# A new prologue for an attention and feed-forward kernel: the first unit's own inverse root, a cubic step, identity matmuls moved, rows handed over by halves

### What is the reference?

```python
xn = _layernorm(x)                                   # over the last axis
qkv = xn @ Wqkv.T + bqkv                             # q, k, v of 16 heads
q = rms_norm(q, qn_w);  k = rms_norm(k, kn_w)        # per head, over 8 columns
attn = softmax(q @ k.T / sqrt(8))
s = (attn @ v) @ Wproj.T + bproj
h = silu(xn @ (w_gate / 127).T) * (xn @ (w_up / 127).T)
g = silu(h @ (w_down / 127).T)
out = x + s * g
```

### What does the change do?

- Layer norm: unit 0's inverse root is taken alone, with four columns, ahead of the sums of unit 1. Unit 1's root is computed in turn with the bound of the weights, operation by operation, and GpSimd normalises unit 1.
- Inverse root everywhere: the guess is one operation instead of two, and one cubic step (four operations) and one Newton step (three) stand in place of three Newton steps (nine). The argument is scaled by 64/9.
- TensorE: nine identity matmuls come first; the first unit's bias, transposes and qkv stand ahead of the columns and of the second unit's; four identity matmuls and one more stand around the first turns; the six behind the first scores are gone. The first rows are turned in the banks of second_qkv.
- ScalarE issues six DMAs instead of twelve, with wqkv second; the others go to SyncE's queue. GpSimd converts the feed-forward weights instead of ScalarE.
- The rows of k are handed over by halves, and the sum of squares of unit 1's q moves from step 1 to step 2.

```diff
--- before.py
+++ after.py
@@ -62,6 +62,7 @@
 SCORE_SCALE = HD ** -0.5
 SAFE_BOUND = 60.0
 RSQRT_MAGIC = 1597463007.0
+ROOT_SCALE = 64.0 / 9.0
 
 
 PIECES = {"gate": T, "up": T, "kD": 1, "kT": 1, "qT": 1, "proj": T, "qkv": 3, "down": HC * T}
@@ -131,7 +132,7 @@
                   + spread("up", 2, (1, 2, 1), 18) + spread("down", 0, (2, 1, 2, 2, 0, 2, 1, 2), 21),
                   3, (8, 13, 16), y_gate=6)
 LAST_TANH_Y_GROUP, LAST_G2_STEP = 60, 30
-Q1_STEPS = {1: (0,), 2: (1, 2), 6: (3,), 8: (4,)}
+Q1_STEPS = {2: (0, 1), 3: (2,), 6: (3,), 8: (4,)}
 X2_STATS_STEP, X2_NORM_STEP, X2_TURN = 3, 17, (17, 18, 19, 21)
 RMS2_STEPS = {0: (0,), 2: (1,), 3: (2,), 4: (3,), 5: (4,)}
 
...
@@ -384,9 +389,20 @@
 
         @block.sync
         def _(sp):
-            for u in range(UNITS):
-                sp.dma_start(x_all[:, u * T:(u + 1) * T, :], x_v[:, u * T:(u + 1) * T, :]).then_inc(
-                    x_first[u] if u < 2 else x_rest, 16)
+            def load_x(u, landed):
+
+                sp.dma_start(x_all[:, u * T:(u + 1) * T, :], x_v[:, u * T:(u + 1) * T, :]).then_inc(landed, 16)
+
+            for u in range(2):
+                load_x(u, x_first[u])
+            sp.dma_start(w_int[:, 0, :], w_gateT).then_inc(ffn_loaded, 16)
+            sp.dma_start(w_int[:, 1, :], w_upT).then_inc(ffn_loaded, 16)
+            sp.dma_start(w_int[:, 2, :], w_downT).then_inc(ffn_loaded, 16)
+            for u in range(2, UNITS):
+                load_x(u, x_rest)
+            sp.dma_start(bqkv_b[:], bqkv.partition_broadcast(P)).then_inc(rest_loaded, 16)
+            sp.dma_start(wproj[:], WprojT).then_inc(rest_loaded, 16)
+            sp.dma_start(bproj_b[:], bproj.partition_broadcast(P)).then_inc(rest_loaded, 16)
             sp.sem_inc(out_stored, 16)
             def store_k(u):
 
@@ -529,11 +545,19 @@
                 some = norm_4[0:1, n, :].rearrange("p (j d x) -> p j d x", j=QUAD, d=HD)
                 src = norm_rows[0:1, m, :].unsqueeze(1).unsqueeze(3).broadcast_to([1, QUAD, HD, PARTS * PARTS])
                 nc.gpsimd.tensor_copy(some, src).then_inc(norm_4_set, 1)
+            pool.wait_ge(ln_ready, 1)
+            for t in range(T, 2 * T):
+                nc.gpsimd.tensor_scalar(xn_of(1)[:, t - T, :], x_all[:, t, :], mv[:, t, 0:1], ln_r[:, t:t + 1],
+                                        ALU.subtract, ALU.mult).then_inc(xn_second, 1)
             pool.wait_ge(columns_ready, 1)
             nc.gpsimd.tensor_scalar(signed[:], columns[:, 2:4], 2.0, -1.0, ALU.mult, ALU.add).then_inc(lower_ready, 1)
             nc.gpsimd.tensor_tensor(lower[:], columns[:, 0:2], columns[:, 2:4], ALU.mult).then_inc(lower_ready, 1)
             pool.wait_ge(lower_ready, 2)
             nc.gpsimd.tensor_tensor(signed[:], signed[:], columns[:, 0:2], ALU.mult).then_inc(lower_ready, 1)
+            pool.wait_ge(lower_ready, 3)
+            pool.wait_ge(bound_ready, 1)
+            for q_column in (signed[:, 1:2], lower[:, 1:2]):
+                nc.gpsimd.tensor_tensor(q_column, q_column, shrink[:, 1:2], ALU.mult).then_inc(lower_ready, 1)
 
             def square(u, tiles, jobs):
                 ws = workspaces[u % 2]
@@ -589,6 +613,9 @@
             for t in range(T, KT):
                 move = copy_v(0, 0, t)
             move.then_inc(v_loaded[0], 1)
+            pool.wait_ge(ffn_loaded, FFN_DMAS * 16)
+            for m in range(3):
+                nc.gpsimd.tensor_copy(w_ffn[:, m, :], w_int[:, m, :]).then_inc(w_ready, 1)
             for q in range(1, QUADS):
                 for t in range(KT):
                     move = copy_v(0, q, t)
...
@@ -730,52 +757,62 @@
 
                 nc.tensor.matmul(bank[:, 0:3 * D], ones_row[:], bias_row, start=True, stop=False)
 
+            keep_warm(9, first_qkv[T - 1])
             pe.wait_ge(row_set, 1)
             pe.wait_ge(bias_loaded, 16)
+            for t in range(T - 1):
+                bias(first_qkv[t])
             for t in range(T):
-                bias(first_qkv[t])
-            bias(second_qkv[0])
-            bias(second_qkv[1])
-            pe.wait_ge(norm_4_set, 4)
-            for n in range(4):
-                last = nc.tensor.matmul(misc[:, n:n + 1], norm_4[0:1, n, :], ones_row[0:1, 0:1], start=True, stop=True)
-            last.then_inc(columns_filled, 1)
-            for u in range(2):
-                bank = (heads_o[:], misc_ap)[u]
-                if u == 1:
-                    pe.wait_ge(columns_ready, 1)
-                for t in range(T):
-                    pe.wait_ge(xn_ready, u * T + t + 1)
-                    last = nc.tensor.transpose(bank[:, t * P:(t + 1) * P], xn_of(u)[:, t, :], ident[:])
-                last.then_inc(xT_filled, 1)
+                pe.wait_ge(xn_ready, t + 1)
+                last = nc.tensor.transpose(heads_o[:, t * P:(t + 1) * P], xn_of(0)[:, t, :], ident[:])
+            last.then_inc(xT_filled, 1)
+            bias(first_qkv[T - 1])
             pe.wait_ge(w_loaded, W_DMAS * 16)
             pe.wait_ge(xT_copied, 1)
             for t in range(T):
                 qkv(0, t, first_qkv[t], start=False).then_inc(qkv0_filled, 1)
+            pe.wait_ge(norm_4_set, 4)
+            for n in range(4):
+                last = nc.tensor.matmul(second_qkv[1][:, n:n + 1], norm_4[0:1, n, :], ones_row[0:1, 0:1],
+                                        start=True, stop=True)
+            last.then_inc(columns_filled, 1)
+            bias(second_qkv[0])
+            bias(second_qkv[2])
+            for t in range(T):
+                pe.wait_ge(xn_second, t + 1)
+                last = nc.tensor.transpose(misc[:, t * P:(t + 1) * P], xn_of(1)[:, t, :], ident[:])
+            last.then_inc(xT_filled, 1)
+            pe.wait_ge(columns_ready, 1)
+            bias(second_qkv[1])
             pe.wait_ge(xT_copied, 2)
             for t in range(T):
-                if t > 1:
+                if t == T - 1:
                     bias(second_qkv[t])
                 qkv(1, t, second_qkv[t], start=False).then_inc(qkv1_filled, 1)
             pe.wait_ge(qk0_ready, T)
             pe.wait_ge(qkv0_taken, T)
             keep_warm(4, first_qkv[2])
             pe.wait_ge(rows_ready, 1)
-            turn_rows(y[:], first_qkv[0]).then_inc(turned, 1)
+            pe.wait_ge(qkv1_taken, 2)
+            turn_rows(y[:], second_qkv[0]).then_inc(turned, 1)
             pe.wait_ge(rows_ready, 2)
-            turn_rows(tanh_y[:], first_qkv[1]).then_inc(turned, 1)
+            turn_rows(tanh_y[:], second_qkv[1]).then_inc(turned, 1)
+            keep_warm(4, first_qkv[2])
             pe.wait_ge(qkv1_taken, T)
             pe.wait_ge(kn_ready, 1)
             pe.wait_ge(qn_ready, 1)
             turn(0, 1, heads_o[:]).then_inc(turned, 1)
             turn(0, 0, misc_ap).then_inc(turned, 1)
+            keep_warm(1, first_qkv[2])
+
+            ROWS_OF_STEP = {0: 2, 1: 3, T: 4, T + 2: 5}
 
             def score_step(n, i):
 
                 q, t = n // KT, n % KT
                 if i == 0 and q == 0:
-                    if t in (0, T):
-                        pe.wait_ge(first_rows, 2 if t == 0 else 3)
+                    if n in ROWS_OF_STEP:
+                        pe.wait_ge(first_rows, ROWS_OF_STEP[n])
                 elif t == 0:
                     pe.wait_ge(kq_loaded[q], kq_landed(q, i))
                 elif t == T and i % 2 == 0:
@@ -820,7 +857,6 @@
                         piece_of(name, arg, piece, i, jobs)
 
             score_step(0, 0)
-            keep_warm(6, banks[:, 4, :])
             run_bodies(body)
             weigh_v(STEPS - 1, UNITS - 1)
             keep_warm(8, banks[:, 4, :])
@@ -835,17 +871,11 @@
         def _(act):
 
             act.dma_start(bias_row, bqkv).then_inc(bias_loaded, 16)
+            act.dma_start(wqkv[:], WqkvT).then_inc(w_loaded, 16)
             act.dma_start(norm_rows[:, 0, :], qn_w[0, 0:HD].partition_broadcast(P)).then_inc(norm_loaded, 16)
             act.dma_start(norm_rows[:, 1, :], kn_w[0, 0:HD].partition_broadcast(P)).then_inc(norm_loaded, 16)
-            act.dma_start(wqkv[:], WqkvT).then_inc(w_loaded, 16)
             act.dma_start(norm_w[:, 0:1], qn_w.rearrange("a p -> p a")).then_inc(w_loaded, 16)
             act.dma_start(norm_w[:, 1:2], kn_w.rearrange("a p -> p a")).then_inc(w_loaded, 16)
-            act.dma_start(bqkv_b[:], bqkv.partition_broadcast(P)).then_inc(ffn_loaded, 16)
-            act.dma_start(w_int[:, 0, :], w_gateT).then_inc(ffn_loaded, 16)
-            act.dma_start(w_int[:, 1, :], w_upT).then_inc(ffn_loaded, 16)
-            act.dma_start(w_int[:, 2, :], w_downT).then_inc(ffn_loaded, 16)
-            act.dma_start(wproj[:], WprojT).then_inc(ffn_loaded, 16)
-            act.dma_start(bproj_b[:], bproj.partition_broadcast(P)).then_inc(ffn_loaded, 16)
 
             def run_general():
                 with act.Fori(0, UNITS) as u:
@@ -897,23 +927,27 @@
                 nc.scalar.activation(workspaces[0].parts[:, m, 0, :].bitcast(F32R), bank, ACT.Identity,
```

(140 more changed lines are left out.)

### Where does the old version spend its time?

One profiled execution on the slowest core, in us unless ns is written; L12 is line 12 of the kernel. 1 busy time (PEld: TensorE's weight loads), 2 busy tenths in 40 slices (PEclk: granted clock), 3 DMA queues, 4 the chain that ended last, 5 costly groups with the idle time before them and its releaser, 6 DMA issues.

```text
span 527.5 us, 15496 instructions
## 1 busy us (share of the span) xinstructions
PE 503.4 (95%) x6300; PEld 187.6 (36%) x6300; DVE 324.5 (62%) x912; ACT 498.8 (95%) x573; POOL 60.4 (11%) x181
## 2 busy tenths in 40 slices
PE   8889999989999999999999999999999899998995
PEld 5444433334334333343334432343323232332332
DVE  5787765788887668685778668665544541223214
ACT  1679999989999999999999999999999999999993
POOL 4220001020500110010501101010300000000000
PEclk9989999999999999999999999999999999999999
DMA  8057300020623302105041210304133210000000
GB/s 232 13 175 247 122 1 23 22 81 3 220 81 123 121 22 80 43 21 162 18 165 62 101 42 21 102 2 140 42 121 122 101 41 22 22 1 21 2 1 22
DMA packets 27611, 39.10 MB, mean 74 GB/s; under 512 B 2449, under 2 KB 11538, under 8 KB 27538
## 3 DMA queue, kind: packets, MB, share of 16 engines
q1 hardware_dynamic: 25952, 36.97, 21.2%
q10 hardware_dynamic: 1586, 1.13, 0.7%
HBM read 19.21 MB, written 18.87 MB: 72 GB/s over the span
## 4 chain that ended last, share of the span: by engine, by line
ACT 52%; issue 34%; PE 8%; DVE 4%; DVEq 1%; ACTq 1%; DMA 0%
ACT probs L931 50%; PE heads_o L804 2%; PE scores L731 2%; ACT tanh_gate L862 1%; PE scores L787 1%; PE misc L633 1%; ACT tanh_y L866 1%; PE scores L638 1%; PE misc L619 1%; ACTq L930 0%; DVE rs_t L952 0%; DVE rs_y L954 0%; DVE rs_t L950 0%; PE misc L741 0%; DMA joined_x<-in_bqkv 0%
## 5 line engine op out<-in xcount | busy, mean ns | idle before, releaser
L931 ACT ACTIVATE probs<-scores 128x1024 f32<-128x1024 f32 x512 | 476.4, 1095 | 3.5 <-PE scores L787 3.2
L804 PE MATMUL heads_o<-probs,v_ring 128*32 128x512 f32 x2048 | 270.1, 599 | 10.9 <-ACT probs L931 7.3
L787 PE MATMUL scores<-q_ring,k_ring 32*128 32x512 f32 x1024 | 129.9, 496 | 3.4 <-ACT probs L931 1.7
L787 PEld LDWEIGHTS scores<-q_ring,k_ring 32*128 32x128 f32 x1024 | 49.3, 181 | 217.8 <-ACT probs L931 176.6
L633 PE MATMUL misc<-xT_ring,w_ffn 128*32 128x128 f32 x1536 | 64.3, 279 | 0.2 <-DVE gate L1144 0.2
L804 PEld LDWEIGHTS heads_o<-probs,v_ring 128*32 128x32 f32 x2048 | 47.0, 108 | 46.0 <-ACT probs L931 32.0
L633 PEld LDWEIGHTS misc<-xT_ring,w_ffn 128*32 128x32 f32 x1536 | 35.3, 109 | 26.7 <-issue 26.0
L1169 DVE STREAM_TRANSPOSE heads_t<-heads_o 128x512 f32<-128x512 f32 x32 | 22.9, 717 | 34.5 <-PE heads_o L804 34.4
L1144 DVE SCALAR_TENSOR_TENSOR gate<-tanh_gate,misc 128x512 f32<-128x512 f32 x24 | 16.5, 688 | 30.9 <-PE misc L633 30.6
L633 PE MATMUL misc<-w_ffn,gate 128*32 128x128 f32 x768 | 34.7, 281 | 0.0
L1142 DVE TENSOR_SCALAR gate<-misc 128x512 f32<-128x512 f32 x24 | 16.6, 692 | 24.1 <-PE misc L633 23.8
(11 more groups left out here) (141 smaller groups left out, 296.7 us busy)
## 6 DMA issues: line engine op xcount, KB each, us to landing
q_ring<-q_rows SPq DMA_DIRECT2D x31, 256.0 KB, 3.0
k_ring<-k_rows SPq DMA_DIRECT2D x30, 256.0 KB, 3.4
k_rows<-a_parts SPq DMA_DIRECT2D x8, 512.0 KB, 3.8
q_rows<-a_parts SPq DMA_DIRECT2D x8, 512.0 KB, 3.9
k_rows<-b_parts SPq DMA_DIRECT2D x8, 512.0 KB, 3.6
q_rows<-b_parts SPq DMA_DIRECT2D x8, 512.0 KB, 4.1
x_all<-in_x SPq DMA_DIRECT2D x8, 256.0 KB, 6.7
out<-joined_x SPq DMA_DIRECT2D x7, 256.0 KB, 2.3
```

The costliest lines, as they stand in the source:

```text
L787: last = nc.tensor.matmul(scores[:, (g + j // 2) % SRING, j % 2, :], k_ring[rows, q, t * P:(t + 1) * P].bitcast(F32R), q_ring[rows, q, :]. ...
L804: last = nc.tensor.matmul(heads_o[j * VW:(j + 1) * VW, :], v_ring[:, q, t, j, :], probs[:, (2 * n + j // 2) % PRING, j % 2, :], start=t == ...
L931: nc.scalar.activation(probs[:, g % PRING, :, :], scores[:, (i * GROUPS + g) % SRING, :, :], ACT.Exp, scale=SCORE_SCALE).then_inc(probs_re ...
```

### What were the times without the change?

| | before |
|---|---|
| median of 3 runs | 528.61 us (528.56 to 529.25) |
| profiled execution, its own time | 529.26 us |
| its span in the trace | 527.5 us |
| ScalarE (ACT) busy | 498.8 us, 95% |
| TensorE (PE) busy | 503.4 us, 95% |
| VectorE (DVE) busy | 324.5 us, 62% |
| GpSimd (POOL) busy | 60.4 us, 11% |
| exponentials (ACT, L931) | 512, 476.4 us busy |
| all idle time just before an exponential | 3.5 us |

### Faster or slower?

The kernel now needs 0.69% more time.

The change made the kernel slower. The median of 16 executions is 533.9 us (529.3 to 535.3) beside 529.68 us (528.3 to 530.3) for the kernel before; ratio 1.0069, interval 1.0051 to 1.0086. A second sample of ten, on another occasion, gave 530.97 us and 1.0028 (0.9999 to 1.0057), a difference that its interval does not clear. One execution of that sample (2,485 us) and one of a later run (653 us) stand far off and are left out of the ratios. The executions of the changed kernel do not agree among themselves as those of the kernel before do: they lie anywhere from 529 to 535 us, and the one that was profiled first took 529.27 us (span 527.5 us), so it is the quickest.

What follows compares the result with a forecast made beforehand. VectorE's serial small operations were taken to bound the prologue until ScalarE's first exponential; 4.4 us (earlier first exponential) + 0.6 + 1.2 (pauses closed) = 6.2, less 0.2 held back, gave 522.6 us, range 521.0 to 525.0.

Steps and rivals of the forecast that it cites:

- 0.2 held back: Allowance of 0.2 us taken off the forecast gain for GpSimd's slower normalisation and a late copy.
- Until the first exponential VectorE's small operations bind: Prologue: VectorE's serial small operations bind until ScalarE's first exponential, which began at 28.76 us before the change.
- Unit 0's own root and normalisation would be done at 8.5 us: Prologue, layer norm: unit 0 no longer waits for the second unit's rows and is normalised at 8.5, 2.6 us earlier.
- VectorE's work for the second unit, until 12.9, would bound what follows: Prologue: the second unit's sums (1.35 us) and root with the weights' bound (3.0) hold VectorE until about 12.9.
- the mean squares' root would start at 15.5: Prologue: after four copies and reductions (2.6 us) on VectorE this root starts at 15.5, where it had begun at 18.93.
- The cubic root saves 1.0 us: Root of the mean squares: three operations fewer than twelve (4.21 us) save about 1.0; it ends at 18.8, not 23.14.
- From the root's end to the first exponential the way is the same, 5.6 us: End of the prologue: the way from the mean squares' root to the first exponential is unchanged.
- the forecast 24.4: Forecast start in us of ScalarE's first exponential, 4.4 us earlier than in the kernel before.
- The pauses of 0.63 and 1.25 us go: ScalarE's pauses before 31.32 and 38.18 close, the second by a shorter second rows' chain and early half; 0.6 and 1.2 gained.
- The rival for a slower kernel: First six attention steps: TensorE stays at 1.2 GHz, each about 1.2 us over ScalarE's pace, 529.6 us; slower had 0.02.

### Why was the prediction wrong?

The forecast was 522.6 us, 6.0 us gained (6.2 by its sum, less 0.2 held back); the kernel became 0.7% slower (533.9 beside 529.7 us, ratio 1.0069, 1.0051 to 1.0086), and 0.3% in a second sample whose interval reaches to no difference (531.0 beside 529.6, 0.9999 to 1.0057). Its quickest executions, 529.3 us, are level with the kernel before; the others are up to 6 us longer. In short, TensorE's in-order queue took the whole forecast gain, and on top of that a chain in that queue is lengthened by stretches at 1.2 GHz, by 4.8 us between the two executions that were traced.

**The main cause, why nothing was gained.** The last part of the prologue's critical work moved from VectorE to TensorE's in-order queue. In the kernel before, VectorE writes the first rows at 23.99 us and TensorE, done with both units' qkv and some identity matmuls at 23.3, turns them at once. In the changed kernel three things stand between the two qkv stages that had run ahead of the first: the columns (eight one-column instructions), two of the second unit's biases (matmuls of one row) and that unit's transposes. From the end of the first qkv to the end of the second TensorE took 4.6 us before (17.79 to 22.43) and 9.4 after (16.38 to 25.75, the quickest execution). By the rows, an estimate: 1.1 for the columns, 1.5 for the two biases, 0.6 for the transposes, and 1.7 for a stretch of 3.4 us at 1.2 GHz. Eight identity instructions (0.89 us), there before as well, follow.

TensorE is busy without a break until 28.9 us; VectorE's rows, ready at 21.5 and 22.2, are turned from 26.5 on, and VectorE idles 4.39 us. In a kernel with the layer norm of both units done together again, and the clock at 2.4 GHz from 15.6 us on, this queue still set the first exponential at 28.56 us; with twenty more identity matmuls in the queue it began at 36.21 us and the kernel took 535.9; that trace has 3.4 us more at 1.2 GHz before the turns, worth about 1.7 of the 6.1 us (an estimate). So it is shown that TensorE's queue is the bound; that columns and biases put back in their old place would set it free is not, as no run did it.

**The clock, why most executions are slower.** A chain of TensorE's own work pays for every stretch at 1.2 GHz; a qkv instruction takes 0.64 us in one and 0.32 outside. Two pairs of traces with the same instructions in the same order show it, from the end of the first qkv to the end of the turns. In the changed kernel this took 12.5 us with 3.4 us at the low clock (529.3 us in all) and 17.2 us with 13.7 at it (533.7 in all): 4.8 us more, where half of the additional low time is 5.1. With the units' layer norm together it took 10.3 us with no low stretch (528.0 in all) and 15.2 with 10.3 us at the low clock (534.7 in all): 4.9 more, where half is 5.1. In the changed kernel the first exponential began at 30.09 and 34.79 us accordingly. This holds for the longer execution that was traced, one of a kind with four of the first sixteen (mean granted clock 0.980 or 0.981); seven others took 534.1 to 535.3 us at the mean clock of the quickest, 0.987 to 0.988, and no trace of the changed kernel shows what they lose. In the kernel before, where VectorE's root stands between the first qkv and the turns, the sixteen executions lay within 2 us, and those of three later samples within 3.0 to 3.9 us.

Point by point:

- *Until the first exponential VectorE's small operations bind.* Only from the first qkv on. In the chain of the kernel before, TensorE's biases, columns, transposes and first qkv stand from 2.35 to 17.79 us, and TensorE began the first transposes at 11.80, 1.5 us after the first normalised tile was ready. The error was harmless for the first qkv, which did start 2.8 us earlier, but it hid what the columns and biases would cost elsewhere in that queue.
- *Unit 0's own root and normalisation would be done at 8.5 us instead of 11.1.* It was done at 9.19. Right in mechanism; the first small operation took 0.63 us, and 0.7 of the 2.6 was lost.
- *VectorE's work for the second unit, until 12.9, would bound what follows, and the mean squares' root would start at 15.5.* Wrong. VectorE's work was done at 13.8, and the root started at 17.53. Of the 2.0 us, 0.9 was there by then; the other 1.1 is idle time of VectorE, which waited for the first qkv. That ran at 1.2 GHz from 10.89 to 16.38, although the nine identity matmuls at the start had brought the clock up, as it fell again at 9.7 us. I had priced no wait for the qkv at all.
- *The cubic root saves 1.0 us.* It took 3.18 instead of 4.21 us. Right, and put alone into the kernel before, for all its roots, it gave 526.8 beside 530.1 us, a ratio of 0.9935 (0.9917 to 0.9952). Between the profiled executions the first exponential came 1.5 us earlier (27.30), and the pause of 0.63 us went with the stretch at 1.2 GHz in which it lay.
- *From the root's end to the first exponential the way is the same, 5.6 us.* This is the step that failed. It was 9.4 us in the quickest execution (20.71 to 30.09) and 14.1 in the longer one (20.66 to 34.79). With the start of the root that makes the 5.7 us between the forecast 24.4 and the measured 30.09: 1.9 at the root's end, 3.8 behind it. I followed VectorE's row and did not ask when TensorE's queue would be free; before, it had been free only 0.7 us ahead of the rows, so any gain on VectorE beyond that needed a shorter queue, and the change made it longer.
- *The pauses of 0.63 and 1.25 us go, the first because the six identity matmuls behind the first scores are gone.* The first went, but hardly for that reason: it stayed away with the six put back, and it also went in the kernel before with the new root alone, which keeps them. In the kernel before they met a stretch at 1.2 GHz (about 26.5 to 29.9 us), and in neither of the other two. The second became 0.30 and 0.65 us, one for each half of the second rows. In all 0.9 of 1.9 us was gained.
- *The rival for a slower kernel was a low clock in the attention's first six steps.* The clock was the right suspect and the place wrong: the low clock came in the second qkv and the turns. (Six steps at 1.2 us on top of 522.6 give 529.8, not the stated 529.6.) With the six identity matmuls behind the first scores put back the kernel was no faster (ratio 1.0049 beside 1.0028).

Of the parts, the nine identity matmuls alone, ahead of the kernel before, made it slower (532.9 beside 529.8 us, ratio 1.004, 1.001 to 1.0069), but taking them out of the changed kernel gave nothing (1.0023, against 1.0028 with them). With the units' layer norm together the time was 534.0 us, and 534.3 without the nine as well. So none of the parts that were tried carries the loss alone. The banks of the first turns, the DMA queues, GpSimd's conversion of the weights and the handover by halves were not tried by themselves.

What stays open: which condition gives an execution the long low stretch, and what the seven untraced executions lose. The same program fell to 1.2 GHz at 9.7 us in one execution and at 8.8 in another, and its second low stretch lasted 3.4 and 13.7 us. The Trainium skill, "TensorE: Matmul & The Clock Gate", section "What's actually happening", says that the activity monitor's window runs freely and does not restart with the kernel; by that, the same instructions may be judged differently from one execution to the next. The falls at 9.7 and 8.8 us agree with it and do not prove it.

### What carries over to other kernels?

Before you price a shortened chain, walk it through the other in-order queues that it passes: for each hand-over ask when the receiving engine's queue reaches that instruction, not only when the data is ready. Filler and one-off work belong where the engine waits for something else; between two stages of a chain they become part of it. And a chain that runs on TensorE ahead of steady work should be priced at both levels of its clock, with several executions looked at, since one trace may be the lucky one. And of a change in many parts, measure the parts alone: here the new root by itself was worth 3.3 us (ratio 0.9935), which the rest of the change more than took back.

### What did the runs show of the hardware?

- Identity matmuls did not hold the clock. Nine at the start brought it up by about 5.6 us (a bias matmul behind them took 0.42 us instead of 0.67), and it fell again at 8.6 to 9.9 us while one-row biases and transposes followed. With twenty more laid around the biases it fell at 8.9 us and stayed low longer, until 19.2.
- The granted clock printed for the first microseconds need not be what TensorE ran at. In the kernel before it reads 1.00 from the start, but until 15.7 us a 384-column instruction takes 0.64 us, as in the recorded low stretches of the other traces, and 0.32 from then on. Nor does the mean clock sort executions: with the nine identity matmuls alone, an execution of 533.8 us had a mean of 0.998 and one of 529.0 us had 0.991.
- GpSimd needed 3.14 us to subtract and scale four tiles of 128 x 128, where VectorE took 1.11. It was not on the chain (done at 17.1, taken up by TensorE at 18.8; spans on GpSimd are rough). The Trainium skill, "GPSIMD Engine Reference", section "4.1 Engine selection", calls one-input operations on GpSimd roughly line-rate; here the operation with two per-row scalars was 2.8 times slower, and the measurement decides.
